# Three of the five filler steps of TensorE taken out of each body of a four-block sequence kernel

## The diff under test

The step f_quad is deleted, with its three places in ORDER. f_ffn stays, twice in the list, one behind (0, "d_norm") during the scores and one behind (-1, "b_norm", 1) during the gates. The remaining steps keep their order, and the prologue keeps its fillers.

```diff
@@ ORDER
             (0, "a_quanth", 0, 0), (-1, "c_hidden", 1, 1, 0), (0, "a_quanth", 0, 1), (-1, "c_hidden", 1, 1, 1),
-            (-1, "f_quad", 0), (-1, "c_hidden", 1, 2, 0), (-1, "c_hidden", 1, 2, 1), (0, "a_turnh", 0),
-            (0, "a_quanth", 1, 0), (-1, "f_quad", 1), (0, "a_quanth", 1, 1), (-1, "f_quad", 2), (-1, "c_hidden", 1, 3, 0),
-            (-1, "c_hidden", 1, 3, 1), (-1, "c_hidden", 2, 0, 0), (0, "a_turnh", 1), (0, "a_down"), (1, "a_turn"),
+            (-1, "c_hidden", 1, 2, 0), (-1, "c_hidden", 1, 2, 1), (0, "a_turnh", 0), (0, "a_quanth", 1, 0),
+            (0, "a_quanth", 1, 1), (-1, "c_hidden", 1, 3, 0), (-1, "c_hidden", 1, 3, 1), (-1, "c_hidden", 2, 0, 0),
+            (0, "a_turnh", 1), (0, "a_down"), (1, "a_turn"), (-1, "c_hidden", 2, 0, 1), (-1, "c_hidden", 2, 1, 0),
...
@@ TensorE's steps
-            def f_quad(i, n):
-                fill(bank[Q3])
-
...
-                     "f_quad": f_quad, "f_ffn": f_ffn}
+                     "f_ffn": f_ffn}
```

More of the change, by code:

```diff
@@ L295, in build @@
             (0, "a_quanth", 0, 0), (-1, "c_hidden", 1, 1, 0), (0, "a_quanth", 0, 1), (-1, "c_hidden", 1, 1, 1),
-            (-1, "f_quad", 0), (-1, "c_hidden", 1, 2, 0), (-1, "c_hidden", 1, 2, 1), (0, "a_turnh", 0),
-            (0, "a_quanth", 1, 0), (-1, "f_quad", 1), (0, "a_quanth", 1, 1), (-1, "f_quad", 2), (-1, "c_hidden", 1, 3, 0),
-            (-1, "c_hidden", 1, 3, 1), (-1, "c_hidden", 2, 0, 0), (0, "a_turnh", 1), (0, "a_down"), (1, "a_turn"),
-            (-1, "c_hidden", 2, 0, 1), (-1, "c_hidden", 2, 1, 0), (1, "a_proj", 0), (0, "a_norm2"), (0, "b_turn"),
@@ new lines, in build @@
+            (0, "a_quanth", 1, 1), (-1, "c_hidden", 1, 3, 0), (-1, "c_hidden", 1, 3, 1), (-1, "c_hidden", 2, 0, 0),
+            (0, "a_turnh", 1), (0, "a_down"), (1, "a_turn"), (-1, "c_hidden", 2, 0, 1), (-1, "c_hidden", 2, 1, 0),
+            (1, "a_proj", 0), (0, "a_norm2"), (0, "b_turn"), (0, "a_normed2"), (1, "a_proj", 1), (0, "b_proj"),
+            (0, "b_values", 0), (0, "b_values", 1), (-1, "c_hidden", 2, 1, 1), (1, "a_scores", 0), (1, "a_scores", 1),
+            (0, "b_turnqk"), (1, "a_scores", 2), (1, "a_scores", 3), (0, "b_max", 0), (1, "a_state", 0),
@@ new lines, in build @@
+            (-1, "d_hidden", 2, 2, 0), (0, "b_max", 1), (1, "a_state", 1), (-1, "d_hidden", 2, 2, 1), (0, "b_max", 2),
+            (1, "a_values", 0), (-1, "d_hidden", 2, 3, 0), (1, "a_values", 1), (0, "b_max", 3), (-1, "d_hidden", 2, 3, 1),
+            (1, "a_y", 0), (0, "b_split"), (1, "a_y", 1), (-1, "d_out", 0), (-1, "d_out", 1), (1, "a_y", 2), (1, "a_y", 3),
+            (0, "b_turnm"), (-1, "d_out", 2), (1, "a_norm"), (0, "b_score", 0), (-1, "d_out", 3), (-1, "d_norm"),
+            (0, "f_ffn", 0), (0, "b_score", 1), (0, "b_weigh", 0), (0, "b_score", 2), (0, "b_weigh", 1), (1, "a_normed"),
@@ L310, in build @@
+            (1, "a_quant"), (0, "b_out", 0), (0, "b_norm", 0), (0, "b_weigh", 2), (0, "b_normed", 0), (1, "a_turnq"),
+            (0, "b_out", 1), (1, "a_gate", 0), (1, "a_up", 0),
         ]
```

## The program it belongs to

```python
x = layernorm(x + linear_attention(x))        # phase a: cumulative sum over K V, 16 heads
gate, up = fp4_linear(x, w_gate), fp4_linear(x, w_up)
h = silu(gate) * up                           # phase a: 352 wide
x = layernorm(x + fp4_linear(h, w_down))      # fp4_linear quantizes its input in blocks of 16
x = layernorm(x + window_attention(x))        # phase b: softmax over a window of 64
h = silu(x @ w1.T * s1) * (x @ w2.T * s2)     # phase c: 512 wide
h = gelu(h @ h1.T * h1_s)                     # phase c: the first inner layer, c_hidden(1, ..)
h = gelu(h @ h2.T * h2_s)                     # phases c, d: the second inner layer
x = layernorm(x + h @ w3.T * s3)              # phase d
```

## Where the time went without the edit

| | |
|---|---|
| time, median of three | 836.06 us |
| profiled execution, its own time / its span | 834.3 us / 832.5 us |
| TensorE (PE) busy | 731.2 us, 88% |
| VectorE (DVE) busy | 518.0 us, 62% |
| ScalarE (ACT) busy | 357.1 us, 43% |
| mean granted TensorE clock | 0.967 of full speed |
| chain that ended last, by engine | PE 56%, DVE 32%, ACT 4%, issue 3%, POOL 2% |
| L1149, filler into quad (f_quad) | 96 matmuls, 379 ns median each as recorded |
| L1149, filler into bank (f_ffn and a_fill) | 88 matmuls |

### Its profile

One profiled execution on the slowest core, in us unless ns is written; L12 is line 12 of the kernel. 1 busy time (PEld: TensorE's weight loads), 2 busy tenths in 40 slices (PEclk: granted clock), 3 DMA queues, 4 the chain that ended last, 5 costly groups with the idle time before them and its releaser, 6 DMA issues.

```text
span 832.5 us, 28218 instructions
## 1 busy us (share of the span) xinstructions
PE 731.2 (88%) x13019; PEld 554.2 (67%) x13019; DVE 518.0 (62%) x1081; ACT 357.1 (43%) x593; POOL 52.1 (6%) x107
## 2 busy tenths in 40 slices
PE   4877777999889998999889997999899998979695
PEld 2744555677757876677757775787757775756565
DVE  5657647866567647866677646855677746943430
ACT  4233223553444533663354533662454443633252
POOL 1010000000110001000100011000100011000100
PEclk9898859999999999999999999999999999999798
DMA  7000000000000000000000000000000000000000
GB/s 231 2 15 1 2 17 3 1 2 3 4 1 26 3 4 3 26 1 4 4 1 26 3 4 2 26 2 4 4 0 26 3 4 3 13 2 2 2 13 14
DMA packets 13495, 10.54 MB, mean 13 GB/s; under 512 B 753, under 2 KB 12097, under 8 KB 13377
## 3 DMA queue, kind: packets, MB, share of 16 engines
q1 hardware_dynamic: 13376, 8.74, 3.5%
HBM read 6.64 MB, written 2.10 MB: 10 GB/s over the span
## 4 chain that ended last, share of the span: by engine, by line
PE 56%; DVE 32%; ACT 4%; issue 3%; POOL 2%; SPq 1%; DMA 1%; DVEq 0%; ACTq 0%; POOLq 0%
PE bank L1194 4%; PE bank L1205 4%; DVE rope_c L799 3%; PE bank L1198 3%; PE bank L1195 3%; PE bank L947 3%; PE quad L1052 3%; PE bank L1175 3%; PE bank L1011 2%; DVE x L701 2%; DVE shared L643 2%; PE quad L1088 2%; DVE q_amax L633 2%; PE bank L964 2%; DVE ln_st L687 2%
## 5 line engine op out<-in xcount | busy, mean ns | idle before, releaser
L1194 PE MATMUL bank<-hid_f,hh_T 128*128 128x512 f32 x256 | 110.0, 430 | 0.0
L1198 PE MATMUL bank<-hid_f,hh_T 128*128 128x512 f32 x256 | 100.7, 393 | 0.0
L1195 PE MATMUL bank<-hid_f,hh_T 128*128 128x512 f32 x256 | 100.3, 392 | 0.0
L786 DVE TENSOR_REDUCE max_w<-quad 128x16 f32<-128x1536 f32 x32 | 56.2, 1757 | 41.6 <-PE quad L1065 41.6
L1194 PEld LDWEIGHTS bank<-hid_f,hh_T 128*128 128x128 f32 x256 | 48.1, 188 | 12.8
L1198 PEld LDWEIGHTS bank<-hid_f,hh_T 128*128 128x128 f32 x256 | 48.0, 188 | 11.4
L1195 PEld LDWEIGHTS bank<-hid_f,hh_T 128*128 128x128 f32 x256 | 48.2, 188 | 9.3
L431 POOL TENSOR_TENSOR ln_ve<-ln_mv,eps 128x4 f32<-128x4 f32 (+1 forms) x40 | 7.9, 199 | 733.0 <-DVE ln_mv L692 733.0
L825 DVE TENSOR_TENSOR hid_f<-shared,hid_f 128x512 fp32r<-128x512 f32 x64 | 43.4, 687 | 11.7 <-ACT hid_f L567 10.9
L558 ACT ACTIVATE hh_nat<-quad 128x1920 f32<-128x1920 f32 x16 | 28.3, 1771 | 39.2 <-PE quad L1111 39.2
L590 ACT ACTIVATE shared<-bank,s_cols 128x512 f32<-128x512 f32 x32 | 21.8, 683 | 45.4 <-PE bank L1198 45.4
(11 more groups left out here) (223 smaller groups left out, 1675.8 us busy)
## 6 DMA issues: line engine op xcount, KB each, us to landing
x_in<-in_L_attn_X_dram SPq DMA_DIRECT2D x8, 256.0 KB, 2.9
hh_nat<-in_L_ffn_h_w_dram SPq DMA_DIRECT2D x2, 1024.0 KB
out_dram<-x_out SPq DMA_DIRECT2D x8, 256.0 KB, 2.4
shared_w<-in_L_ffn_w_w_dram SPq DMA_DIRECT2D x2, 256.0 KB
cst<-in_consts_dram SPq DMA_DIRECT2D x1, 436.0 KB, 3.3
x<-in_L_ffn_w_w_dram SPq DMA_DIRECT2D x1, 256.0 KB
yT_w<-in_L_attn_w_attn_dram SPq DMA_DIRECT2D x1, 192.0 KB, 2.5
shared_w<-in_L_ffn_w_down_dram SPq DMA_DIRECT2D x1, 176.0 KB, 2.4
```

Of the source, the lines that this page charges most:

```text
L786: dve.tensor_reduce(max_w[:, t, :, :], by_head(quad).rearrange("p r m k n -> p r m (k n)"), AX.X, ALU.max, negate=True).then_inc(v["max"], 1)
L1194: pe.matmul(ps, w[:, 0, k, :], x[:, 0, k, :], start=(k == 0), stop=False)
L1195: pe.matmul(ps, w[:, 1, k, :], x[:, 0, k, :], start=False, stop=False)
L1198: last = pe.matmul(ps, w[:, 0, k, :], x[:, 1, k, :], start=False, stop=(k == NK - 1))
```

## A guess before measuring

VectorE's quantization was taken to bound seven bodies, which gain nothing, and TensorE the last, which gains 2.62 us: 836.06 - 2.6 = 833.4 us, range 829.8 to 837.0 us.

## Measured

New time over old: 1.0043, so close to no change.

The kernel with the three steps taken out takes 838.84 us (median of 22 runs, 832.00 to 843.62); the kernel before, measured beside it, takes 834.58 us (22 runs, 831.55 to 839.21). The ratio is 1.0043 with a 95% interval of 1.0027 to 1.0060: slower by 3.6 us, and clear of noise. (The ratios here are taken from all the runs and are not the quotients of two medians; the medians alone differ by 4.3 us.) The profiled execution took 834.28 us and is one of the shorter ones; its span, 832.5 us, happens to equal that of the profile before. The two spans therefore can't be subtracted, and the stretches have to be compared one by one.

What follows compares the result with a forecast made beforehand.

Steps and rivals of the forecast that it cites:

- the seven bodies gain nothing from a shorter list: In all bodies but the last, VectorE's quantization of the next sequence's hidden tensor sets the pace; removing filler gains nothing.
- the last body gains 2.62 us: No next sequence there, TensorE busy without a gap; filler of 0.88 and 1.74 us on the chain comes off the end.
- the gap would be 2.25 us before the second turn: In the seven bodies, TensorE's wait for the quantized second half grows from 0.51 us by 1.74 us.
- The wait before the first turn: In the seven bodies, TensorE without filler waits about 0.88 us more before the first turn.
- the clock would hold behind the new gap: After the 2.25 us gap in the seven bodies: nearer to 1.93 us (full speed kept) than 3.40 us (fall to half).
- The slower end that was named: The gap drops the clock in all seven bodies, 2.8 us each, 20 us in all less 2.6, ending at 853 us.
- The 5.6 us: Length of a clock fall behind the new gap, 2.6 + 3.0 us at the lower level, half of it lost.
- The chances: For the whole kernel: 0.22 faster by over 0.5%, 0.65 within it, 0.13 slower.
- The likeliest case: Whole kernel at 833.4 us, or -0.31%, with only the last body's gain counted.

Runs made afterwards that it cites:

- the narrow filler: Against the kernel before, the twelve filler matmuls in each of seven bodies have 32 columns in place of 512, last body unchanged: 839.02 us, ratio 1.0064.

## Looking back

### Why the prediction was wrong

**The main cause.** Without the filler TensorE waits 2.24 us in place of 0.51 us before it turns the second half of the quantized tensor (the second turn of a body, in what follows), and behind that wait the granted clock falls from 2.4 to 1.2 GHz for about 3.4 us, in four of seven bodies of the profiled run. The chain of waits runs through TensorE just there: the product with w_down behind the turn takes 3.82 to 4.58 us in these four in place of 2.94. Over all profiles with the long wait a body with a fall takes 94.20 us on the mean, one without 92.78. With the last two of the three steps taken out of the seven bodies alone the kernel takes 842.91 us against 834.08 us (ratio 1.0115, 1.0074 to 1.0156); with the first step alone taken out it is not slower (832.39 us, ratio 0.9988), and no fall is seen behind the second turns.

**That the seven bodies gain nothing from a shorter list.** Right. VectorE's quantization sets when the turn can start, filler or not: where the clock holds, a body takes 92.78 us with the gap (the mean of 11) and 92.79 us with the filler (of 6).

**That the last body gains 2.62 us.** Right. There the filler lay on the chain, and from the first gate matmul to the output product that body went from 32.89 to 30.33 us, 2.56 us less.

**That the gap would be 2.25 us before the second turn.** Right: 2.24 us. The wait before the first turn was to grow by 0.88 us and is 0.67 us, where the kernel before has none.

**That the clock would hold behind the new gap.** This is the step that failed: the sum put the clock at nothing, and the falls cost more than the last body won. It was argued from one place in one profile, a gap of 1.93 us near 736 us that left the clock at 1.00, and from one gap of 3.40 us with a fall. The 1.93 us gap stands outside the edited steps. It is there in all six profiles (the kernel before, the kernel after and the four with parts of the filler left out of the seven bodies) at 1.90 to 1.94 us, and in the other five the clock falls within 2 us of its end. In two of the kernels (the one with only the first of the three steps left out, the one with the second and third left out) no fall stands between the seventh second turn and this gap. The windows of the first of these, whose gap ends at 735.81 us:

```profile
736.00:737.00 1.00, 0.47 (x4) 1.00 0.00 0
737.00:738.00 1.00, 0.85 (x3) 0.77 0.00 0
738.00:739.00 1.00, 1.00 (x4) 0.50 0.08 16
739.00:740.00 1.00, 1.00 (x4) 0.50 0.00 0
740.00:741.00 1.00, 1.00 (x41) 0.53 0.00 0
```

The one profile read before the forecast was the lucky one of six. So a gap of about 2 us is neither safe nor fatal: in the four profiles that have it before the second turn it was followed by a fall in 16 of 28 cases. The Trainium skill, "TensorE: Matmul & The Clock Gate", in "The HAM clock gate", says that the gate's activity window is free-running and does not reset with the kernel. The traces agree as far as they can show it: in the kernel after, the same operations and the same wait of 2.24 us lead to a fall in four bodies and to none in three.

**The slower end that was named.** The mechanism was named, as a fall in all seven bodies at 2.8 us each, ending at 853 us, and both terms of that were too large. The 5.6 us were read from two windows around an earlier fall, in the prologue, which the next window (93 to 96 us, clock 0.79) shows to go on to 6.8 us; the falls behind the new gap last 3.4 us. At half speed that is 1.7 us, and the bodies show about 1.42 us a fall. Nor does every body have one. Four falls cost 5.7 us, and less the 2.6 won that is 3.1 us; 3.6 us were measured. The chances named a loss of over 0.5% with 0.13 and a result within 0.5% with 0.65. The ratio of 1.0043 (1.0027 to 1.0060) lies at the slower edge of the latter, while the time lies above the range, which ended at 837.0 us. The likeliest case should have held falls: at 4 falls of 7 the forecast would have been 836.06 + 3.1 = 839.2 us.

**What stays open.** Sixteen falls in 28 second turns would cost 4 x 1.42 = 5.7 us a run. By the ratios of all runs the narrow filler cost 5.3 us, no filler in the seven bodies 8.7 us, and only the second and third steps out 9.6 us; the lower ends of the last two intervals, 0.58% and 0.74%, are 4.8 and 6.2 us. The mean granted clocks of all runs (0.9602 to 0.9615 in these three, 0.9716 in the kernel before) point to 5.0 to 5.6 falls more a run than in the kernel before, which at 1.42 us each is 7.0 to 8.0 us, an estimate that takes a fall to cost the same wherever it stands. So more falls than 4 a run probably belong to the loss. The profiles show such falls behind other gaps from 737 us on, and with no filler in the seven bodies the profiled run took 556.56 us from the first to the seventh second turn, where the kernel before took 556.71, and lost 3.7 us behind the seventh. But the kernel with only the first step out has two such late falls in its profile as well and isn't slower, and how often the kernel before has them is not known. No run separates the length of the gap from the TensorE work that is missing in it: leaving out the first step takes four matmuls a body away, and leaving out the other two takes eight.

### What to carry to other kernels

Filler matmuls that look free, because the engine would only wait, have to be judged by the wait that they close and by what comes behind it: here the last eight of the twelve matmuls a body hold the clock for work that is on the chain, the first four can go without a loss (832.39 us against 834.08), and all twelve cost 2.6 us in the last body, where TensorE has no wait. Remove filler where TensorE is busy without a gap, and keep it where taking it out opens a gap of about 2 us ahead of TensorE work that others wait for. A gap that left the clock up in one place of one profile proves nothing; look at every recurrence of it, in several profiles, and forecast with a share of falls times the cost of one.

### What the runs showed of the hardware

- A wait of 1.96 to 2.26 us between dense matmuls was followed by a fall to 1.2 GHz in 16 of 28 cases, one of 0.5 us in none of 14, although a wait of 0.67 us stood about 7 us ahead of seven of these.
- Each of these 16 falls lasted about 3.4 us (in one, windows with clocks of 0.67, 0.50 and 0.98 over 2 us each) and then ended while TensorE worked on. On the mean it added 1.42 us to a body. The Trainium skill, "TensorE: Matmul & The Clock Gate", in "HAM oscillation — how this bites in real kernels", takes the penalty as the throttled time times one minus the ratio of the clocks. By that rule, an estimate, 3.4 us would cost 1.7 us. The traces agree nearly: a product that ran inside a fall took 4.57 us in place of 2.94, 1.63 us more, and the body as a whole lost 1.42 us.
- Twelve matmuls of 32 columns a body close little of the gap: the wait was 1.97 us with them and 2.24 us without, and the clock fell in five of seven bodies.
